# Tile scheduler with two equal 64-row lanes, a third x1 buffer, a rearranged start and norms turned by DMA

## The edit

- `plan()` may begin a dense job in either 64-row lane; a job that is through in one lane is parked and goes on in the other. Attention products may be grouped by 4 instead of 6, and several assumed durations differ. Where ready scores and a full-row step compete, the rule is another one too.
- `x1f` has three buffers instead of two. To make room, the last rows of the weights lie in `ctxt` and `x1t` at the start, which are one tensor each now, and `g2` lies in `fo`.
- At the start, x is turned by TensorE and copied by VectorE for the first 3 tiles, k and q for the first 2, instead of by DMA transposes. Loads of x for tiles 2 to 4 wait for the thirds of the projection weight. The transfers of `bob` and `wo` are issued at the first rotation instead of after the first item of GpSimd. The subtraction of the last row from the feed-forward weight, which stood at the end of the weight set-up, is now four items of the plan with the lowest priority.
- From tile 2 on, the norms of q and k go by one DMA to DRAM (128 x 2) and by a second one back, spread to 128 partitions x 256; VectorE takes the largest of those.

```diff
-X1_BUFS = 2
+X1_BUFS = 3
...
-PE_MM, PE_FULL, PE_AV, PE_SWITCH = 228, 216, 36, 100
-AV_GROUP = 6
+PE_MM, PE_FULL, PE_AV, PE_SWITCH = 219, 216, 35, 105
+AV_GROUP = 4
+PE_X, PE_QK, PE_NORM = 3, 2, 2
+WEIGHTS = 11800
+ALIAS = {"xtd": "xt", "xc": "xt", "ktd": "kt", "kc": "kt", "qtd": "qt", "qc": "qt"}
...
+        "fsub": ("DVE", 6, 1160, 1250, [(k,) for k in range(4)], lambda k: (("st1", 2, 1),)),
...
+        "nr1": ("SP", 0, 420, 2500, [(g,) for g in range(PE_NORM, NTILES)],
+                lambda g: (("sq", g), old("nr2", g - 1) if g > PE_NORM else None)),
+        "nr2": ("SP", 0, 420, 2500, [(g,) for g in range(PE_NORM, NTILES)], lambda g: (("nr1", g), old("bmax", g - 1))),
+        "ctd": ("SP", 0, 1200, DMA_TR, tiles, lambda g: (("norm", g, 3), old("wo", g - 2, 1))),
+        "x1d": ("SP", 0, 1200, DMA_TR, tiles, lambda g: (("x1b", g), ("fsub", 3), old("ffn", g - 2, 1))),
+        "ktd": ("SP", 1, 1200, DMA_TR, [(g,) for g in range(PE_QK, NTILES)],
                 lambda g: (("rotp", g, 0), ("s", first[g - QT_BUFS + 1] - 1) if g >= QT_BUFS else None,
                            ("s", first[NT] - 1) if g >= KV_SLOTS else None)),
-        "qtd": ("SP", 1, 90, DMA_TR, tiles, lambda g: (("rotp", g, 2), ("ktd", g))),
-        "xtd": ("SP", 1, 90, DMA_TR, tiles, lambda g: (("xb", g), old("qkv", g - 2, 2))),
-        "yo": ("SP", 2, 90, 3500, tiles, lambda g: (("y", g),)),
-        "load": ("SP", 3, 90, 4000, [(g,) for g in range(2, NTILES)],
-                 lambda g: (("x1", g - X_BUFS) if g >= X_BUFS else ("xtd", g - 2),)),
+        "qtd": ("SP", 1, 1200, DMA_TR, [(g,) for g in range(PE_QK, NTILES)], lambda g: (("rotp", g, 2), ("ktd", g))),
+        "xc": ("DVE", 0, 600, 690, [(g,) for g in range(PE_X)], lambda g: (("xp", g), old("qkv", g - 2, 2))),
+        "kc": ("DVE", 0, 220, 300, [(g,) for g in range(PE_QK)], lambda g: (("kp", g),)),
+        "qc": ("DVE", 0, 600, 690, [(g,) for g in range(PE_QK)], lambda g: (("qp", g),)),
+        "xtd": ("SP", 1, 1200, DMA_TR, [(g,) for g in range(PE_X, NTILES)], lambda g: (("xb", g), old("qkv", g - 2, 2))),
+        "yo": ("SP", 2, 420, 3500, tiles, lambda g: (("y", g),)),
+        "load": ("SP", 3, 420, 4000, [(g,) for g in range(2, NTILES)],
+                 lambda g: (("x1", g - X_BUFS) if g >= X_BUFS else ("wqd", g - 2),)),
...
-    def backlog(t, free, lo, job):
+    def backlog(t, free):
         room = len(free) - (0 if av_held[0] is not None else 1)
         n = 0
         for what, n_half in (("qkv", 3), ("wo", 2), ("ffn", 2)):
             g, nb = divmod(pos[what], n_half)
             while nb < n_half and g < NTILES and ready(t, *job_inputs(what, g, nb)):
                 n, nb = n + 1, nb + 1
-        return (lo is not None) + min(n, room)
+        return max(0, min(n, room))
+
+    def transpose_of(t, free):
+        for what, src, n in (("nt", ("sq",), PE_NORM), ("kp", ("rotp", 0), PE_QK), ("qp", ("rotp", 2), PE_QK),
+                             ("xp", ("xb",), PE_X)):
+            g = turn[what]
+            if g < n and free and ready(t, (src[0], g) + src[1:]):
+                return what, g
+        return None
 
...
+            tr = transpose_of(t, free)
+            fresh = backlog(t, free)
+            pick = {}
+            for at_row in (0, 64):
+                if lane[at_row] is not None:
+                    pick[at_row] = lane[at_row]
+            for at_row in (0, 64):
+                if at_row not in pick:
+                    for p in parked:
+                        if p["need"] == at_row and p["steps"] >= 2:
+                            pick[at_row] = p
+                            break
+            left = fresh
+            if 0 not in pick and left:
+                pick[0] = "new"
+                left -= 1
+            if 64 not in pick and left and not any(p["need"] == 64 for p in parked) and (
+                    not isinstance(pick.get(0), dict) or pick[0]["top"] - pick[0][0] >= kn["early"]):
+                pick[64] = "new"
+                left -= 1
+            late = [p for p in parked if p["need"] not in pick]
             act = None
             if mode == 64:
-                second = hi is not None or bool(waiting)
                 if can_s:
                     act = "s"
-                elif can_kt or n_av >= AV_GROUP or (n_av and not room):
+                elif tr or n_av >= AV_GROUP or (n_av and not room):
                     act = "switch"
-                elif can_lo and (second or backlog(t, free, lo, job) >= 2):
+                elif len(pick) == 2:
                     act = "d"
-                elif n_av or (can_lo and not second):
+                elif n_av or (kn["full"] and lane[64] is None and not parked and (fresh if lane[0] is None else not lane[0][64])):
                     act = "switch"
-                elif can_d and not (lo is None and soon(t)):
+                elif pick and not (0 not in pick and soon(t)):
+                    act = "d"
+                elif late and not pick:
                     act = "d"
             else:
-                if can_kt:
-                    act = "kt"
+                if tr:
+                    act = "t"
                 elif n_av and not (can_s and group >= 3 * AV_GROUP):
                     act = "av"
-                elif can_s and (queued <= kn["lazy"] or not can_lo):
+                elif can_s:
                     act = "switch"
-                elif can_lo and (waiting or hi is not None or backlog(t, free, lo, job) >= 2):
+                elif len(pick) == 2:
                     act = "switch"
-                elif can_lo:
+                elif lane[64] is None and not parked and (fresh if lane[0] is None else not lane[0][64]):
                     act = "f"
-                elif can_d:
+                elif pick or late:
                     act = "switch"
...
+                def begin():
+                    job = next_job(t, free)
+                    take(job, free[:1])
+                    del free[:1]
+                    pos[job[0]] += 1
+                    return {"job": job, 0: 0, 64: 0, "top": 7, "begun": False}
+
+                end = t + (PE_FULL if act == "f" else PE_MM)
+                parts, ended = [], []
+                if act == "f":
+                    if lane[0] is None:
+                        lane[0] = begin()
+                    w = lane[0]
+                    m = w["top"]
+                    w["top"] -= 1
+                    over = [w[r] > w["top"] for r in (0, 64)]
+                    parts.append((w, m, all(over), over[0] and not over[1], 0))
+                    if over[0]:
+                        ended.append(0)
+                    order["PE"].append(("f", w["job"] + (m, not w["begun"], all(over), over[0] and not over[1], 0)))
+                    w["begun"] = True
+                else:
+                    item = [None, None]
+                    if not pick:
+                        pick = {late[0]["need"]: late[0]}
                         end += 300
-                if lo:
-                    handed = lo["lo"] == lo["top"]
-                    a = lo["job"] + (lo["lo"], not lo["begun"], False, handed)
-                    lo["begun"] = True
-                    lo["lo"] += 1
-                    waiting = [(w, n + 1, k) for w, n, k in waiting]
-                    if handed:
-                        lowers += 1
-                        waiting.append((lo, 0, lowers))
-                        lo = None
-                if hi:
-                    b = hi["job"] + (hi["hi"], False, hi["hi"] == hi["top"], False)
-                    hi["hi"] += 1
-                    if hi["hi"] > hi["top"]:
-                        done[hi["job"]] = end + 166 + SEEN
-                        hi = None
-                order["PE"].append(("d", a, b, upper))
+                    for at_row in (0, 64):
+                        if at_row not in pick:
+                            continue
+                        w, wait = pick[at_row], 0
+                        if w == "new":
+                            w = begin()
+                        elif lane[at_row] is None:
+                            parked.remove(w)
+                            wait = w["index"]
+                        lane[at_row] = w
+                        m = w[at_row]
+                        w[at_row] += 1
+                        over = [w[r] > w["top"] for r in (0, 64)]
+                        last, mine = all(over), over[0 if at_row == 0 else 1]
+                        item[at_row // 64] = w["job"] + (m, not w["begun"], last, mine and not last, wait)
+                        w["begun"] = True
+                        if mine:
+                            ended.append(at_row)
+                    order["PE"].append(("d", item[0], item[1]))
+                    for p in parked:
+                        p["steps"] += 1
+                for at_row in ended:
+                    w, lane[at_row] = lane[at_row], None
```

(139 more changed lines are left out.)

310 lines of the change are left out of this document (182 added, 128 removed).

## The computation

```python
def block(x):                       # x: 16 x 2048 x 1024, f32
    h = layernorm(x)
    q, k, v = h @ Wq + bq, h @ Wk + bk, h @ Wv + bv     # 16 heads of q, 4 of k and v, head size 64
    q, k = rotary(q), rotary(k)     # even and odd columns, concatenated
    a = softmax(causal(q @ k.T / 8)) @ v                # per head, k and v shared by 4 heads
    x = x + layernorm(a @ Wo + bo)
    h = layernorm(x)
    r, i = split(h)                 # 512 columns each
    f = concat(r @ Wr.T - i @ Wi.T + br, r @ Wi.T + i @ Wr.T + bi)
    return x + layernorm(f)         # Wr, Wi: 512 x 512, unfolded from two small tensors each
```

## Baseline

| | us |
|---|---|
| median of 3 runs | 981.07 |
| lowest and highest | 979.09, 1011.97 |
| the profiled execution | 979.34 |
| its span, slowest core (core 1) | 977.8 |
| spans of the eight cores | 966.7 to 977.8 |
| PE busy | 824.6 (84%) |
| ACT busy | 619.8 (63%) |
| DVE busy | 604.5 (62%) |
| POOL busy | 524.6 (54%) |

### Its profile

How to read it: one execution, slowest core, us unless ns; L and a number is a source line. 1 busy time by engine, 2 the same in 40 slices (tenths; PEclk the granted TensorE clock), 3 DMA queues, 4 the chain that set the end, 5 groups by cost and what they waited for, 6 DMA issues and landing times.

```text
span 977.8 us, 27085 instructions; the slowest of 8 cores (966.7 to 977.8 us)
## 1 busy us (share of the span) xinstructions
PE 824.6 (84%) x9186; PEld 433.8 (44%) x9186; DVE 604.5 (62%) x1344; ACT 619.8 (63%) x681; POOL 524.6 (54%) x753
## 2 busy tenths in 40 slices
PE   1038898899999999998999788899999999999953
PEld 1004444454545455554554344444454545554431
DVE  7054575667676677664666575777667676653551
ACT  2002454657878869897985326377689888997910
POOL 5044565667656466653556565666556655443332
PEclk9978797999999999997999697999999999997985
DMA  9914334344333343513433423342333334231021
GB/s 171 177 44 71 58 72 87 81 83 96 91 78 71 101 83 89 89 58 68 91 80 69 98 55 92 82 110 69 90 81 91 80 77 67 74 45 54 17 62 32
DMA packets 158997, 77.82 MB, mean 80 GB/s; under 512 B 145872, under 2 KB 149104, under 8 KB 158864
## 3 DMA queue, kind: packets, MB, share of 16 engines
q1 hardware_dynamic: 154128, 69.89, 32.0%
q0 software_dynamic: 4736, 6.21, 4.1%
HBM read 29.33 MB, written 16.78 MB: 47 GB/s over the span
## 4 chain that ended last, share of the span: by engine, by line
PE 50%; DVE 10%; issue 10%; POOL 10%; DMA 10%; ACT 6%; SPq 1%; DVEq 0%; POOLq 0%; ACTq 0%
PE dn_ps L646 31%; PE s_ps L704 10%; PE dn_ps L725 8%; DMA xf<-x 5%; ACT e_s L1031 4%; POOL rot L1095 4%; DVE st L776 3%; DMA x1t<-x1b 2%; DMA ctxt<-ctxs 2%; DMA xt_s<-xb 1%; ACT sqs L1013 1%; POOL e_s L1103 1%; DVE pb L839 1%; DVE x1f L928 1%; PE dn_ps L693 1%
## 5 line engine op out<-in xcount | busy, mean ns | idle before, releaser
L1031 ACT ACTIVATE e_s<-s_ps,cbias 128x1024 bf16<-128x1024 f32 x544 | 564.8, 1120 | 179.8 <-PE s_ps L704 166.8
L646 PE MATMUL dn_ps<-wqkv_s,xt_s 64*128 64x512 bf16 (+1 forms) x1503 | 295.6, 390 | 54.7 <-DVE wqkv_s L792 47.9
L646 PE MATMUL dn_ps<-wffn_s,x1t 64*128 64x512 bf16 (+1 forms) x1015 | 230.4, 398 | 22.0 <-DMA x1t<-x1b 19.2
L704 PE MATMUL s_ps<-qt_s,kt_s 64*128 64x512 bf16 x1088 | 228.7, 392 | 14.5 <-ACT e_s L1031 13.2
L646 PE MATMUL dn_ps<-wo_s,ctxt 64*128 64x512 bf16 (+1 forms) x1002 | 226.3, 393 | 8.3 <-DMA ctxt<-ctxs 6.6
L725 PE MATMUL dn_ps<-v_s,e_s 128*128 128x65 bf16 x4276 | 174.2, 196 | 19.1 <-ACT e_s L1031 7.0
L725 PEld LDWEIGHTS dn_ps<-v_s,e_s 128*128 128x128 bf16 x4276 | 149.3, 99 | 84.1 <-issue 83.1
L646 PEld LDWEIGHTS dn_ps<-wqkv_s,xt_s 64*128 64x128 bf16 (+1 forms) x1503 | 110.6, 96 | 132.5 <-issue 75.1
L704 PEld LDWEIGHTS s_ps<-qt_s,kt_s 64*128 64x128 bf16 x1088 | 64.2, 95 | 129.2 <-issue 115.2
L646 PEld LDWEIGHTS dn_ps<-wffn_s,x1t 64*128 64x128 bf16 (+1 forms) x1015 | 84.6, 98 | 79.5 <-issue 42.6
L1095 POOL TENSOR_TENSOR rot<-pa,pb 128x256 bf16<-128x256 f32 (+1 forms) x96 | 73.1, 761 | 80.9 <-DVE pb L839 79.4
(11 more groups left out here) (77 smaller groups left out, 695.6 us busy)
## 6 DMA issues: line engine op xcount, KB each, us to landing
xf<-x SPq DMA_DIRECT2D x32, 512.0 KB, 3.9
y<-x1f SPq DMA_DIRECT2D x32, 512.0 KB, 2.8
wqkv_s<-wqkv POOLq DMA_DIRECT2D x6, 512.0 KB, 21.4
wo_s<-wo POOLq DMA_DIRECT2D x2, 1024.0 KB, 38.8
bob<-bo POOLq DMA_DIRECT2D x1, 512.0 KB, 28.7
xt_s<-xb SPq DMA_TRANSPOSE x32, 3.1
kt_s<-rot SPq DMA_TRANSPOSE x32, 2.3
qt_s<-rot SPq DMA_TRANSPOSE x32, 3.1
```

The source lines that it names most:

```text
L646: mm = t.matmul(f32_of(job), src[rows, m * 128:(m + 1) * 128], w[rows, m * width + nb * 512:m * width + (nb + 1) * 512], start=start, stop ...
L704: mm = t.matmul(ps[:, o + 512 * b:o + 512 * b + 512], ktv[rows, H, kv_slot(g, blk)], qt[g % QT_BUFS][rows, 4 * H * 128:(4 * H + 4) * 128], ...
L1031: a.activation(out=bass.AP(esb, ea, [[E_WIDTH, 128], [eb - ea, 2], [1, 512]]), in_=bass.AP(ps, o, [[2048, 128], [512, 2], [1, 512]]), func ...
```

## Timing with the edit

Run time went up by 17.7%.

| | before | after |
|---|---|---|
| median, us | 982.12 (4 runs beside the new kernel) | 1154.15 (1151.78 to 1155.65, 4 runs) |
| the profiled execution: time, span of its slowest core | 979.34, 977.8 | 1153.94, 1152.4 (core 4) |
| mean granted clock, over the cores | 0.932 to 0.949 | 0.841 to 0.862 |
| PE busy, ACT busy, us | 824.6, 619.8 | 853.0, 627.1 |

The change makes the kernel slower by 17.7%: the ratio is 1.177, with a 95% interval of 1.1709 to 1.1832.

What follows compares the result with a forecast made beforehand. The prediction took TensorE to bound the kernel outside its ends. Start -22, norms -10, attention groups +4, third x1 buffer and freer lanes -5 us: 981 - 33 = 948 us, range 932 to 965.

Steps and rivals of the forecast that it cites:

- The price of the norm transfers: Norms of q and k: two dependent transfers, put at about 2.5 to 3 us, with SyncE waiting between them.
- unloading TensorE: Norm transposes leave TensorE for 30 tiles, saving busy time, tile shape changes and waits for the squares: -10 us net.
- the strongest danger: Norm transfers delay score biases 5 us, costing 50 us in ten short tiles: about 1003 us; slower by over 2%: 0.05.
- The start: Kernel start: first projection near 30 us instead of 56.51, with later weight thirds and wo eating some lead: -22 us net.
- The freer lanes: Dense matmul scheduling on TensorE: little to gain as lanes are full; -5 us together with the third x1 buffer.
- nearly all in pairs: TensorE from 300 to 400 us: 616 half-row matmuls pair up, a pair about every 0.22 us, worth 68 us.
- the sequence boundary: From 500 to 600 us, PE busy 85.33 us at clock 0.86: the only place where freer scheduling can gain.
- the third buffer: A third x1 buffer, counted together with the freer lanes as -5 us.
- the smaller attention groups: Attention products in groups of four instead of six mean more changes of shape on TensorE: +4 us.

## Afterwards

### Why the prediction was wrong

948 us were forecast, and 1154.15 were measured. The main cause of the outcome is a part that was booked as a gain: the norms of q and k by two dependent DMAs. With the norms of all tiles back on TensorE and everything else of the change kept, the kernel took 921.6 us. The DMAs therefore cost 232 us, and the rest of the change gained 60 us. In the kernel before, with the norms by DMA as the only change, they cost 296 us (one run).

1. **The price of the norm transfers was the step that failed.** The forecast took 10 us of gain from unloading TensorE, and kept the transfers as the strongest danger, with 2.5 to 3 us each, 5 us per tile, and at worst 50 us. Its price was that of the stores of y in the kernel before, 512 KB each, which landed after 2.8 us in the median and never over 4.7 us on the profiled core, with transposes issued close to them. The trace after shows 11 to 17 us for a pair in nearly all tiles; the first transfer alone, 1 KB, lies between 2.7 and 10.5 us. It needs no near neighbours for that: one of 8.2 us had nothing else of its core's queue under way. And the danger was counted for the ten short tiles only, since a bias that comes late seemed harmless elsewhere. (The time given with that danger, 1003 us, also doesn't follow from its terms: 948 and 50 make 998.)

2. **Late data was priced, but not the engines that stand in line for it.** Every engine works in an order fixed ahead, made with 2.5 us per transfer. VectorE stood 246.2 us at the largest norm, with the normalisation of the context and the emptying of result banks behind it, and SyncE stood 144.0 us between the two transfers, with transposes and loads behind it. In one tile TensorE was seen to stand 9.56 us for a normalisation that had been ready to run. Taken away step by step: with the transfers still made and waited for by SyncE, but the norms taken from TensorE, the kernel took 1058.0 us; with SyncE's wait between them gone too, 985.5 us; with no such transfers, 921.6 us. So roughly 96 us hang on VectorE's use of the late result, 72 us on SyncE's wait, and 64 us on the presence of the transfers. The two kernels in the middle were run once each, and the cores of the 1058 us run ended 70 us apart, so this split is coarse. The first of its steps also puts the norm transposes back on TensorE and changes the planned order, and the second also lets the two transfers run side by side.

3. **A better plan gives half of it back.** With 7.5 and 7.0 us assumed for the transfers and nothing else changed, the kernel took 1035.0 us (one run). VectorE's wait at the largest norm fell from 246.2 to 2.8 us. The other 113 us over the kernel with norms on TensorE stay. The chain that ended last in that kernel has none of the norm transfers, but 205 us of DMA, 187 of them ordinary transposes and loads of x, where the kernel with norms on TensorE has 88 and 70 us. So what stays is mainly other transfers that are late or slow; how much is slower landing and how much later issue wasn't separated.

4. **The clock was lower where TensorE idled.** From 300 to 400 us PE was busy 79.84 us at a granted clock of 0.86 of full speed, where before it was 96.17 us at 1.00. With the norms back on TensorE the mean clock of the cores is 0.938 to 0.947, as before. That the idling lowered the clock is the likely reading; no run separates the two.

5. **The start was forecast rightly in kind, and its size isn't isolated.** The first projection was put near 30 us with a net gain of 22 us. It began at 25.3 us instead of 56.5, and with norms on TensorE the first tile was stored 31.8 us earlier than before and the last one 60.5 us. No run has the new start alone, so its net share of the 60 us isn't known.

6. **The freer lanes were sized from one busy stretch.** The forecast held that dense matmuls come out nearly all in pairs. For the stretch it looked at, 300 to 400 us, that is right: 297 pairs and 21 half-row matmuls alone. It expected a gain only around the sequence boundary, and together with the third buffer put it at 5 us, less 4 us for the smaller attention groups. That was too small. The plan of the kernel before has 466 dense steps that use one 64-row lane only, mostly in the thin stretches (78 from 100 to 200 us, 73 from 500 to 600, 130 after 800); with the freer lanes there are 122, and more full-row steps. That is 172 dense steps fewer in all, an estimated 37 us at 0.216 us. The busy time of the dense matmuls fell by some 45 us, that of the attention products rose by some 14 us, and PE's as a whole fell by about 25 us. What of this is lanes and what is the other new rules and durations of the plan wasn't separated. The third x1 buffer has no part in it: with two buffers the kernel took 913.1 and 914.6 us.

All that was booked beside the norms, start, lanes, buffer and groups, was a gain of 23 us, and it measured 60. So the direction of that part was right, and its size was not.

### What to carry to other kernels

A tiny transfer that an engine waits for in the middle of a fixed order costs its landing on every item, and the queue of the engine that issues it pays too. Don't price it by the median of another kind of transfer, however near in the queue: here 512 KB stores landed in 2.8 us and 1 KB of norms in mostly 6 to 10.5 us. Try one such transfer in the kernel first, and multiply by all tiles before calling it harmless. When engines follow a plan made ahead, a duration that is too short does harm of its own: 10 us too little for a pair of transfers cost 119 of the 232 us here, so compare the assumed durations with the trace. And when the busiest stretch looks full, count the half-empty steps in the thin stretches too.

### What the runs showed of the hardware

- A transfer of 1 KB from 128 partitions to DRAM landed after 2.7 to 3.5 us at its quickest and after 7 to 10.5 us in 20 of 30 tiles (slowest core of the kernel after). Its bytes are not what takes the time: the trace shows the last of its 128 packets of 8 bytes done after 1.5 us in the median, and the last increment of its semaphore after 7.7 us. One of 8.2 us had nothing else of its core's queue under way.
- The Trainium skill, page "DMA: Bandwidth & Descriptors", section "Latency and other measured facts", gives about 2 us as the fixed cost of a DMA and says that a lighter load on HBM makes it smaller. The quickest first transfer here, 2.7 us, is near that; the usual 7 to 8 us is far above it.
- The small transfers slow others as well. With them made and nobody waiting for the second, transposes of the rotated and normalised tiles took up to 9.8 to 15.6 us instead of mostly up to 6.2, with medians only 0.2 to 0.6 us higher, and the kernel was 64 us slower. Whether the 8-byte rows of the first transfer, the 128-fold read of the second or something else does it wasn't tried.
- SyncE's wait between the two dependent transfers held its queue for 144.0 us, and it was worth about 72 us when nothing else depended on it. The Trainium skill, page "DMA: Bandwidth & Descriptors", section "Two DMAs through the same engine are not ordered", says that the issuing engine has to wait for the first one's semaphore before it issues the second, and that being on the same queue doesn't replace it. No run here shows what a dependent transfer reads without it.
